# Half of a symmetric score matrix computed once and turned, with newly written instruction orders

## The chip, the cores and the metric

The kernel runs on one core of a Trainium2 chip. The metric is device time in microseconds, the median of three runs. A profile is one further execution, recorded by the hardware profiler.

## What is computed

32 graphs of 256 nodes with 128 features each, `adj` an integer matrix of 256x256 per graph. Four layers follow each other, each applied to `relu(layernorm(x))` and added to `x`: a transformer block (attention of 8 heads masked by `adj`, then a feed-forward net), a graph attention, a relational attention, a second graph attention with an ELU. The relational layer is the one whose arithmetic is changed:

```python
def _edge_scores(h, a_k):
    e = jnp.einsum('bid,bjd->bij', h * a_k[:, 0], h)
    return jax.nn.leaky_relu(e, negative_slope=LEAKY_SLOPE)
scores = jnp.where(adj == 1, e_0, NEG_INF)
scores = jnp.where(adj == 2, e_1, scores)
scores = jnp.where(adj == 3, e_2, scores)
scores = jnp.where(adj == 4, e_3, scores)
alpha = jax.nn.softmax(scores, axis=-1)
return jnp.einsum('bij,bjd->bid', alpha, h)
```

Each `e_k` is symmetric: element (i, j) is the sum over d of a_k[d] h[i, d] h[j, d]. `adj` is not symmetric.

## The kernel before

A graph's 256 rows are two tiles of 128 (T = 2). All work of a graph is cut into small functions, each for one engine (`scores_chunk`, `pick`, `leaky`, ...). Each takes a graph and waits on semaphores only for what it needs. The program is a software pipeline over passes t = -1 to 39. `run` calls, for every pass, one list of functions per engine, and each entry names its graph by a lag: `pick(at(6), 1)` in pass t works on graph t - 6. Passes below 6 use the list `beginning`, passes 6 to 31 `iteration`, later ones `ending`, and entries whose graph does not exist are skipped. A graph enters at lag 0 or 1 (`front`: layer norm, queries, keys, values) and leaves at lag 8 (`gat3`, ELU, store). Every engine works strictly in the order of its list, so a wait holds up all that stands behind it.

- Attention needs scores twice: `scores_chunk` (L1449, TensorE) feeds the row maxima `max_chunk` (L1055, VectorE); `turned_chunk` (L1477, L1479) gives the transposed scores, whose exponentials are `exps` (L701, ScalarE) and whose product with the values is `weigh_values` (L1494). Queries and keys go through DRAM (`store_parts`, `restack` on the sync queue).
- Relational layer: `scaled_heads` (L779, ScalarE) scales the turned rows by a_r. `rel_scores` (L1577) multiplies them by all rows, per relation two products of 128x256 in 32-bit floats. `relation` (L1147, VectorE) makes the mask adj == r + 1, and `pick` (L1160) copies the scores of that relation under the mask. After the fourth `pick` follow `leaky` (L788, ScalarE), `picked_max` (L1169), `probs`, `probs_turned` (L809), `layer_out` (L1603).
- L1345 is the helper of all transposes of 32-bit data on TensorE. L1539 is the second feed-forward product (`ffn_out`), eight products of 128 columns. L1204 is the first VectorE instruction of `elu_end`, once per graph at lag 8, and serves as the mark of a pass.
- The small TensorE results share three PSUM banks `small0` to `small2`. `USES` names the bank of each use, and `bank_free` makes TensorE wait until the use before it in the same bank has been read.

## Time and profile before

| | us |
|---|---|
| median of 3 runs (lowest, highest) | 870.68 (870.18, 872.74) |
| profiled execution, its own time | 872.07 |
| its span, first to last instruction | 870.3 |
| TensorE, ScalarE, VectorE, GpSimd busy | 803.3, 725.6, 704.7, 492.8 |
| mean granted TensorE clock | 0.964 |

The span is what the profile's rows add up to. The profiled execution's time is 1.8 us above it. "Busy" is the time in which an engine had an instruction under way.

### The profile page before, as it was taken

Reading aid. Unit: us, or ns where it says so; the run is one execution under the profiler, and the core shown is the slowest. Engines: PE = TensorE matmul, PEld = TensorE weight load, DVE = VectorE, ACT = ScalarE, POOL = GpSimd, SP = SyncE. Lnnn points to the kernel's source line nnn. Section 1 sums busy time; section 2 is a strip of 40 time slices with the busy share of each in tenths; the row PEclk is TensorE's granted clock in tenths of the full one; section 3 lists DMA queues with packets and bytes.
Section 4 is the critical chain, followed back from the end, with each engine's and each line's share of the span. In section 5 each row is a group of like instructions: output and inputs, shape, how many; then the busy total and the mean of one; then the engine's idle time right before and its main releaser. Section 6 shows DMA issues by size and latency. Waiting matters only on the chain.

```text
span 870.3 us, 23524 instructions
## 1 busy us (share of the span) xinstructions
PE 803.3 (92%) x6360; PEld 665.3 (76%) x6360; DVE 704.7 (81%) x3093; ACT 725.6 (83%) x1793; POOL 492.8 (57%) x1129
## 2 busy tenths in 40 slices
PE   3689999999999999999999999999999999997653
PEld 2356788888888888888888888888888888876442
DVE  3677788989888989889898888998898988856541
ACT  1257799999999999999999999999999998997642
POOL 3346566666666676676666666666766664444311
PEclk9589999999999999999999999999999999999885
DMA  4442222222232232223222222222222222000000
GB/s 114 112 131 73 78 67 70 63 75 81 80 81 65 78 80 73 68 68 72 63 81 81 81 73 70 78 74 69 66 75 62 81 57 61 9 8 7 8 6 12
DMA packets 91921, 57.63 MB, mean 66 GB/s; under 512 B 10896, under 2 KB 87696, under 8 KB 91792
## 3 DMA queue, kind: packets, MB, share of 16 engines
q1 hardware_dynamic: 90016, 55.29, 23.4%
q8 instruction: 53, 0.87, 0.5%
q10 hardware_dynamic: 1776, 0.85, 0.4%
q14 instruction: 76, 0.62, 0.3%
HBM read 39.07 MB, written 16.78 MB: 64 GB/s over the span
## 4 chain that ended last, share of the span: by engine, by line
PE 86%; issue 4%; DVE 3%; ACT 3%; DMA 1%; POOL 1%; SPq 1%; POOLq 0%; ACTq 0%
PE small L1345 13%; PE small L1577 12%; PE small L1603 10%; PE small L1539 7%; PE small L1527 6%; PE o_ps L1494 6%; PE s_ps L1449 6%; PE st_ps L1479 6%; PE st_ps L1477 6%; PE small L1553 4%; PE small L1426 3%; PE small L1436 2%; PE small L1516 2%; DMA bqkv_c<-in_L_gnn_bqkv_dram 1%; PE small L1414 1%
## 5 line engine op out<-in xcount | busy, mean ns | idle before, releaser
L1055 DVE CUSTOM_DVE_ANT_0 masked<-s_ps,pen 128x256 bf16<-128x256 f32 x512 | 192.4, 415 | 6.8 <-PE s_ps L1449 6.1
L701 ACT ACTIVATE pT<-st_ps 128x512 f32<-128x512 f32 x256 | 150.9, 602 | 6.9 <-PE st_ps L1479 6.4
L1577 PE MATMUL small<-hT_rel,hTa 128*128 128x256 f32 x512 | 129.8, 387 | 0.0
L1160 DVE COPY_PREDICATED u_rel<-rel_is,small 128x512 f32<-128x512 uint16 x128 | 93.3, 729 | 23.7 <-PE small L1577 16.4
L1577 PEld LDWEIGHTS small<-hT_rel,hTa 128*128 128x128 f32 x512 | 92.1, 195 | 9.8 <-DVE u_rel L1160 0.3
L1449 PE MATMUL s_ps<-ks,qs 96*128 96x256 bf16 x512 | 95.7, 278 | 3.3 <-DMA ks<-scratch_dram 2.1
L1479 PE MATMUL st_ps<-qs,ks 98*128 98x256 bf16 x512 | 98.5, 273 | 0.0
L1477 PE MATMUL st_ps<-pen,identb 128*128 128x512 bf16 x256 | 97.6, 381 | 0.0
L432 POOL TENSOR_SCALAR vareps_ln<-moments_ln 128x2 f32<-128x2 f32 x64 | 12.6, 197 | 139.9 <-DVE moments_ln L1011 139.9
L1479 PEld LDWEIGHTS st_ps<-qs,ks 98*128 98x128 bf16 x512 | 50.5, 99 | 34.2 <-issue 0.6
L1603 PE MATMUL small<-vals_gat,prT_gat 128*128 128x129 f32 x512 | 70.5, 281 | 2.4 <-ACT prT_gat L809 1.6
L1603 PEld LDWEIGHTS small<-vals_gat,prT_gat 128*128 128x128 f32 x512 | 65.3, 193 | 4.9 <-DVE u_rel L1160 2.0
L653 ACT ACTIVATE y_ln<-r,shift_ln,rstd_ln 128x128 f32<-128x128 f32 x128 | 56.0, 486 | 13.4 <-POOL shift_ln L441 13.3
L779 ACT ACTIVATE hTa<-hT_rel,rel_c 128x256 f32<-128x256 f32 x128 | 65.5, 514 | 0.0
L1449 PEld LDWEIGHTS s_ps<-ks,qs 96*128 96x128 bf16 x512 | 46.9, 99 | 23.4 <-issue 11.5
L1539 PE MATMUL small<-w2T,hid 128*128 128x128 f32 x512 | 62.6, 275 | 0.5 <-ACT hid L744 0.3
L1527 PE MATMUL small<-x1T,w1T 128*128 128x256 f32 x256 | 61.5, 380 | 0.7 <-ACT x1T L730 0.5
L1494 PE MATMUL o_ps<-pT,v_aug 128*32 128x256 f32 x1024 | 61.9, 382 | 0.0
L653 ACT ACTIVATE y_gat<-x,shift_gat,rstd_gat 128x128 f32<-128x128 f32 x128 | 56.0, 490 | 5.7 <-POOL shift_gat L441 5.7
L1539 PEld LDWEIGHTS small<-w2T,hid 128*128 128x128 f32 x512 | 59.7, 192 | 1.2 <-ACT hid L744 1.2
L798 ACT ACTIVATE pr_gat<-e_gat,nm_gat 128x256 f32<-128x256 f32 x128 | 58.0, 509 | 1.3 <-DVE nm_gat L1136 1.3
L767 ACT ACTIVATE u_gat<-small,vals_gat 128x256 f32<-128x256 f32 x128 | 53.1, 468 | 6.0 <-issue 3.1
(158 smaller groups left out, 2232.9 us busy)
## 6 DMA issues: line engine op xcount, KB each, us to landing
scratch_dram<-parts SPq DMA_DIRECT2D x32, 384.0 KB, 2.3
qs<-scratch_dram SPq DMA_DIRECT2D x192, 64.0 KB, 2.9
ks<-scratch_dram SPq DMA_DIRECT2D x192, 64.0 KB, 3.0
adj_i<-in_adj_dram SPq DMA_DIRECT2D x32, 256.0 KB, 2.8
x<-in_x_dram SPq DMA_DIRECT2D x32, 128.0 KB, 2.1
out_dram<-x SPq DMA_DIRECT2D x32, 128.0 KB, 1.8
hid<-in_L_gnn_W_dram ACTq DMA_DIRECT2D x2, 256.0 KB, 6.5
qs<-mT SPq DMA_DIRECT2D x32, 8.0 KB
```

Of the source, the lines that this page charges most:

```text
L653: act.activation(dst[:, t], src[:, t], ACT.Identity if name in ("ln1", "ln2") else ACT.Relu, scale=rstd_t[name][:, v, t:t + 1], bias=shift ...
L701: act.activation(pT[:, n % R_PT], st_ps[:, s % 2], ACT.Exp, scale=QK_SCALE).then_inc(exp_done, 1)
L1055: ins = dve.tensor_tensor_reduce(masked[:, t, i], s_ps[:, t, i], pen0[:, g.place(R_PEN0), t], -1.0, -LOWEST, ALU.add, ALU.min, mx[:, g.pla ...
L1345: return pe.transpose(dst, src, ident[:])
L1449: ins = pe.matmul(s_ps[:, t, i], qs[0:MROW, vs, h0 + i, t * P:(t + 1) * P], ks[0:MROW, vs, h0 + i, :], start=True, stop=True, skip_group_c ...
L1477: pe.matmul(st_ps[:, s % 2], identb[:], mask, start=True, stop=False, skip_group_check=True)
L1479: ins = pe.matmul(st_ps[:, s % 2, i], ks[0:KROWS, vs, h0 + i, t * P:(t + 1) * P], qs[0:KROWS, vs, h0 + i, :], start=False, stop=True, skip ...
L1494: ins = pe.matmul(o_ps[32 * j:32 * j + 32, half], v_aug[:, g.place(R_V), t, 4 * half + j], pT[:, n % R_PT, j % 2], start=(t == 0), stop=(t ...
L1527: ins = pe.matmul(bank(use)[:, i * N:(i + 1) * N], w1T[:, 2 * b + i], x1T[:, g.place(2)], start=True, stop=True)
L1539: ins = pe.matmul(bank("ffn_out")[:, t * P:(t + 1) * P], hid[:, g.place(R_HID), f, t * P:(t + 1) * P], w2T[:, f], start=(f == 0), stop=(f ...
L1577: ins = pe.matmul(bank(use)[:, t * N:(t + 1) * N], hTa[:, r, t * P:(t + 1) * P], hT_t["rel"][:, g.place(2)], start=True, stop=True)
L1603: ins = pe.matmul(bank(use)[:, t * N:t * N + 1 + D], prT_t[name][:, g.place(R_PRT), c, t * P:(t + 1) * P], v, start=(c == 0), stop=(c == T ...
```

## The change

**Arithmetic.** Of each relation's score matrix only three of the four 128x128 blocks are computed: the upper 128x256, and the lower right 128x128. The lower left block is the transpose of the upper right one. It is made once per graph, after the picks: `relations_back` (VectorE) writes the transposed lower left block of `adj` (turned by `adj_turned` on TensorE) over that block of `adj_b`, the masks of the relations are made from it, `pick` reads the upper right block of scores twice (`twice`), and `rel_back` turns the picked block on TensorE. `leaky` becomes three instructions, the third of which reads the turned block from PSUM.

**Rings.** `pen3` gets three buffers instead of one.

**Lags and orders.** One lag more (a graph leaves at lag 9, the store at 10), new banks, new `iteration` lists. `beginning` and `ending` are no longer repeated lists with lags. Each is one long list per engine that is run once: `beginning` stands for the first seven passes and names graphs 0, 1, 2, ... directly; `ending` stands for all after t = 30 and names graphs from the last backwards (`at(0)` is graph 31). 24 repeated passes remain.

```diff
+    ("gat3_probs", 9, 2), ("rel_back", 8, 0), ("hidden1", 6, 1), ("gat3_out", 9, 2), ("hidden0", 6, 0),
+    ("adj_turned", 7, 1), ("gat1_probs", 7, 1), ("ffn_out", 6, 0), ("neg_max", 4, 1), ("gat1_out", 7, 2),
...
-FIRST, LAST = -1, 8
+FIRST, LAST = 7, -1
...
         def run(beginning, iteration, ending):
+            beginning(Graph)
             for t in range(FIRST, B + LAST):
-                part = beginning if t < 6 else ending if t >= B else iteration
-                part(lambda lag: Graph(t - lag) if 0 <= t - lag < B else None)
+                iteration(lambda lag: Graph(t - lag) if 0 <= t - lag < B else None)
+            ending(lambda n: Graph(B - 1 - n))
...
                 act.wait_ge(rel_picked, g.done(RELS))
+                act.wait_ge(filled["rel_back"], g.done())
                 if g.has(1):
                     act.wait_ge(pr_done["rel"], g.past(1, 2))
-                act.activation(e_t["rel"][:], u_t["rel"][:, g.place(R_U)], ACT.Prelu, alpha=SLOPE).then_inc(leaky_done, 1)
+                u, e = u_t["rel"][:, g.place(R_U)], e_t["rel"]
+                act.activation(e[:, 0], u[:, 0], ACT.Prelu, alpha=SLOPE)
+                act.activation(e[:, 1, P:N], u[:, 1, P:N], ACT.Prelu, alpha=SLOPE)
+                act.activation(e[:, 1, 0:P], bank("rel_back")[:, 0:P], ACT.Prelu, alpha=SLOPE).then_inc(leaky_done, 1)
...
+                dve.wait_ge(filled["adj_turned"], g.done())
+                dve.wait_ge(edges_done, g.done())
+                dve.wait_ge(pen_ready[1], g.done())
+                dve.wait_ge(pen_ready[3], g.done())
+                dve.tensor_copy(adj_b[:, g.place(R_ADJ), 1, 0:P], bank("adj_turned")[:, :].bitcast(BF16)[:, 0:P])\
+                    .then_inc(emptied["adj_turned"], 1)
...
+                bank_free("adj_turned", g)
+                pe.wait_ge(adj_kept, g.done())
+                pe.transpose(bank("adj_turned")[:, :].bitcast(BF16)[:, 0:P], adj_b[:, g.place(R_ADJ), 1, 0:P], identb[:])\
+                    .then_inc(filled["adj_turned"], 1)
...
+                bank_free("rel_back", g)
+                pe.wait_ge(rel_picked, g.done(RELS))
+                turn(bank("rel_back")[:, 0:P], u_t["rel"][:, g.place(R_U), 1, 0:P]).then_inc(filled["rel_back"], 1)
...
-                for t in range(T):
-                    ins = pe.matmul(bank(use)[:, t * N:(t + 1) * N], hTa[:, r, t * P:(t + 1) * P],
-                                    hT_t["rel"][:, g.place(2)], start=True, stop=True)
-                ins.then_inc(rel_filled, 1)
+                h = hT_t["rel"][:, g.place(2)]
+                pe.matmul(bank(use)[:, 0:N], hTa[:, r, 0:P], h, start=True, stop=True)
+                pe.matmul(bank(use)[:, N:N + P], hTa[:, r, P:N], h[:, P:N], start=True, stop=True).then_inc(rel_filled, 1)
```

What it does to the order on TensorE at three places follows. First a repeated pass in the middle of the program, around the relational scores (`hTa`), before; `vals_gat` into `small` under L1345 is `gat_logits`, `gat_w` is `gat_values`.

```order
L1516 MATMUL small<-woT,ctxT 128x128 x2
L1577 MATMUL small<-hT_rel,hTa 128x256 x2
L1345 MATMUL small<-ident,y_gat 128x128 x2
...
L1553 MATMUL small<-gat_w,hT_gat 128x130 x2
L1577 MATMUL small<-hT_rel,hTa 128x256 x4
L1345 MATMUL small<-ident,vals_gat 128x128 x2
L1449 MATMUL s_ps<-ks,qs 128x256 x2
L1577 MATMUL small<-hT_rel,hTa 128x256 x2
```

The first three relations stand in one pass, the fourth behind a `gat_logits` and a score chunk of the next. The same place in the change, where L2362 and L2363 are the two products of `rel_scores`:

```order
L2362 MATMUL small<-hT_rel,hTa 128x256
L2363 MATMUL small<-hT_rel,hTa 128x128
L2244 MATMUL st_ps<-pen,identb 128x512
L2246 MATMUL st_ps<-qs,ks 128x256 x2
L2362 MATMUL small<-hT_rel,hTa 128x256
L2363 MATMUL small<-hT_rel,hTa 128x128
L2320 MATMUL small<-gat_w,hT_gat 128x130 x2
L2216 MATMUL s_ps<-ks,qs 128x256 x2
L2362 MATMUL small<-hT_rel,hTa 128x256
L2363 MATMUL small<-hT_rel,hTa 128x128
```

Each relation's second product is now of 128 columns, and all four relations of a graph stand in one pass, within 13 rows. Later in the same pass stand the two new transposes, of `u_rel` (`rel_back`) and of `adj_b` (`adj_turned`):

```order
L2112 MATMUL small<-ident,pr_gat 128x128 x4
L2112 MATMUL small<-ident,u_rel 128x128
L2294 MATMUL small<-x1T,w1T 128x256 x2
L2387 MATMUL small<-vals_gat,prT_gat 128x129 x4
L2294 MATMUL small<-x1T,w1T 128x256 x2
L2343 MATMUL small<-identb,adj_b 128x128
L2244 MATMUL st_ps<-pen,identb 128x512
```

`rel_back` now stands between `probs` of `gat3` (first row) and the first half of `hidden` (`w1T`), `adj_turned` behind the second half and directly ahead of the last part of the attention and `probs` of `gat1`.

Second, the start of the program before, from the first attention scores (`s_ps`) of graph 0 on; `mneg` is `neg_max`, and `y_front` begins the front of graph 2.

```order
L1449 MATMUL s_ps<-ks,qs 128x256 x4
L1436 MATMUL small<-wqkvT,hT_front 128x128 x2
L1449 MATMUL s_ps<-ks,qs 128x256 x12
L1345 MATMUL small<-ident,y_front 128x128 x2
L1426 MATMUL small<-hT_front,wqkvT 128x256 x2
L1459 MATMUL small<-identb,mneg 128x128 x2
...
L1449 MATMUL s_ps<-ks,qs 128x256 x4
L1477 MATMUL st_ps<-pen,identb 128x512
L1479 MATMUL st_ps<-qs,ks 128x256 x2
L1436 MATMUL small<-wqkvT,hT_front 128x128 x2
L1477 MATMUL st_ps<-pen,identb 128x512
L1479 MATMUL st_ps<-qs,ks 128x256 x2
```

Graph 2's front comes after all scores of graph 0, and its adjacency work (L1412 to L1416, at the line of dots) ahead of the scores of graph 1. The same place in the change:

```order
L2216 MATMUL s_ps<-ks,qs 128x256 x2
L2203 MATMUL small<-wqkvT,hT_front 128x128 x2
L2216 MATMUL s_ps<-ks,qs 128x256 x8
L2112 MATMUL small<-ident,y_front 128x128 x2
L2216 MATMUL s_ps<-ks,qs 128x256 x6
L2193 MATMUL small<-hT_front,wqkvT 128x256 x2
L2226 MATMUL small<-identb,mneg 128x128 x2
L2203 MATMUL small<-wqkvT,hT_front 128x128 x2
L2216 MATMUL s_ps<-ks,qs 128x256 x4
L2244 MATMUL st_ps<-pen,identb 128x512
L2246 MATMUL st_ps<-qs,ks 128x256 x2
L2244 MATMUL st_ps<-pen,identb 128x512
```

The turning of graph 2's front rows moves ahead of the last scores of graph 0, and its adjacency work has moved ahead of them all.

Third, the end of the program before, from the turning of graph 31's rows for the relational layer (`y_rel`) on.

```order
L1345 MATMUL small<-ident,y_rel 128x128 x2
...
L1577 MATMUL small<-hT_rel,hTa 128x256 x2
L1345 MATMUL small<-ident,vals_gat 128x128 x2
L1577 MATMUL small<-hT_rel,hTa 128x256 x6
...
L1603 MATMUL small<-vals_gat,prT_gat 128x129 x4
L1345 MATMUL small<-ident,pr_rel 128x128 x4
L1603 MATMUL small<-y_rel,prT_rel 128x129 x4
L1345 MATMUL small<-ident,y_gat 128x128 x2
L1553 MATMUL small<-gat_w,hT_gat 128x130 x2
L1345 MATMUL small<-ident,vals_gat 128x128 x2
L1345 MATMUL small<-ident,pr_gat 128x128 x4
L1603 MATMUL small<-vals_gat,prT_gat 128x129 x4
```

Graph 31's last layer stands alone behind everything. The same place in the change:

```order
L2112 MATMUL small<-ident,y_rel 128x128 x2
...
L2112 MATMUL small<-ident,u_rel 128x128
L2112 MATMUL small<-ident,pr_gat 128x128 x4
L2112 MATMUL small<-ident,pr_rel 128x128 x4
L2387 MATMUL small<-vals_gat,prT_gat 128x129 x4
L2387 MATMUL small<-y_rel,prT_rel 128x129 x4
L2112 MATMUL small<-ident,y_gat 128x128 x2
L2320 MATMUL small<-gat_w,hT_gat 128x130 x2
L2112 MATMUL small<-ident,vals_gat 128x128 x2
L2112 MATMUL small<-ident,pr_gat 128x128 x4
L2387 MATMUL small<-vals_gat,prT_gat 128x129 x4
```

The order is nearly the same: graph 31's last layer still stands alone behind everything, one transpose (`u_rel`) is new, and `probs` of the relational layer has moved ahead of graph 30's last `layer_out`.

## Rows read from the trace of the kernel before

**Rows 1.** Page: granted TensorE clock in 40 equal slices, in tenths

```profile
...
PEclk9589999999999999999999999999999999999885
```

**Rows 2.** Windows: length, busy PE, PEld, DVE, ACT, POOL (instructions), clock, DMA share, GB/s

```profile
...
0.00:88.00 88.00, 60.83 (x385) 41.29 (x385) 53.53 (x234) 36.44 (x81) 37.93 (x82) 0.86 0.41 108
88.00:118.10 30.10, 29.44 (x253) 23.20 (x253) 23.39 (x105) 24.09 (x57) 16.37 (x39) 1.00 0.31 75
118.10:691.60 573.50, 573.31 (x4754) 487.71 (x4753) 516.42 (x2307) 536.62 (x1345) 368.29 (x841) 1.00 0.27 74
...
708.50:733.60 25.10, 24.88 (x200) 20.15 (x200) 21.66 (x94) 22.76 (x57) 13.56 (x30) 1.00 0.20 55
733.60:757.10 23.50, 22.62 (x183) 18.26 (x182) 19.98 (x90) 20.73 (x51) 10.19 (x26) 1.00 0.03 8
757.10:780.30 23.20, 21.14 (x166) 16.76 (x165) 14.35 (x55) 20.56 (x51) 10.74 (x26) 1.00 0.03 8
780.30:804.00 23.70, 19.33 (x143) 16.19 (x143) 14.36 (x54) 18.46 (x45) 10.59 (x26) 0.93 0.02 7
804.00:826.00 22.00, 14.20 (x80) 11.13 (x79) 12.14 (x48) 13.74 (x34) 8.21 (x21) 0.84 0.03 7
826.00:846.10 20.10, 12.30 (x58) 9.76 (x58) 9.00 (x31) 9.71 (x24) 3.27 (x9) 0.83 0.02 7
846.10:870.30 24.20, 8.39 (x32) 6.23 (x32) 4.45 (x19) 6.03 (x14) 2.65 (x6) 0.54 0.04 11
```

**Rows 3.** Timeline of VectorE: pass marks of graphs 0 and 24

```profile
...
135.16 0.29 DVE L1204 TENSOR_SCALAR u_exp<-u_exp 128x256 f32<-128x256 f32 x1 [0.31 <-ACT u_exp L821]
...
708.52 0.28 DVE L1204 TENSOR_SCALAR u_exp<-u_exp 128x256 f32<-128x256 f32 x1
```

**Rows 4.** Chain that ended last, in one repeated pass

```profile
...
317.51 1.73 PE small L1577 x8
...
319.45 0.22 PE s_ps L1449 x2
...
325.35 1.79 PE small L1539 x16
...
327.57 0.44 PE small L1345 x4
328.01 0.11 PE small L1459 x2
```

**Rows 5.** Windows: one repeated pass

```profile
...
308.02:331.89 23.87, 23.87 (x200) 20.33 (x199) 21.30 (x96) 22.35 (x56) 15.26 (x36) 1.00 0.32 74
```

**Rows 6.** Waits from 142 to 690 us: total, times, longest

```profile
...
ACT o_sb L710 <- PE o_ps L1494: 18.3, 22, 0.8
...
ACT y_ln L653 <- POOL shift_ln L441: 6.8, 23, 0.3
```

**Rows 7.** Groups by shape, ScalarE: busy, mean ns

```profile
...
L788 ACT ACTIVATE e_rel<-u_rel 128x512 f32<-128x512 f32 x32 | 21.0, 656 | 0.0
```

**Rows 8.** Timeline of ScalarE in a repeated pass: start, length

```profile
...
312.68 0.40 ACT L670 ACTIVATE hT_gat<-small 128x256 f32<-128x256 f32 x1
312.95 0.41 ACT L690 ACTIVATE v_aug<-small 128x256 f32<-128x256 f32 x1
313.21 0.54 ACT L779 ACTIVATE hTa<-hT_rel,rel_c 128x256 f32<-128x256 f32 x1
```

**Rows 9.** Groups by shape, VectorE: a copy of 128x128

```profile
...
L971 DVE COPY gat_w<-s_ps 128x128 f32<-128x128 f32 x1 | 0.3, 291 | 1.8 <-PE st_ps L1345 1.8
```

**Rows 10.** Timeline of TensorE, start of the program

```profile
...
28.02 0.69 PE L1345 MATMUL small<-ident,y_front 128*128 128x128 f32 x2 [4.25 <-DVE gat_w L982]
```

**Rows 11.** Chain that ended last, start of the program

```profile
...
42.52 3.20 DMA ks<-scratch_dram
```

**Rows 12.** Timeline of TensorE, last but one round of the end

```profile
...
832.77 0.41 PE L1345 MATMUL small<-ident,y_rel 128*128 128x128 f32 x2 [3.25 <-ACT y_rel L653]
...
847.12 0.66 PE L1345 MATMUL small<-ident,pr_rel 128*128 128x128 f32 x4 [1.94 <-DVE u_elu L1209]
```

More of the change, by code:

```diff
@@ L564, in beginning @@
+                x1_offset(at(4))
                 h_offset(at(1))
                 scales("front", at(0))
[L566 to L585 removed]
@@ new lines, in ending @@
+                values0(at(0))
+                turned("gat1", at(4))
+                scaled_heads(at(5), 2)
+                gat_logits("gat3", at(6))
+                scaled_heads(at(5), 3)
+                normalise("ln1", at(3))
+                gat_values("gat1", at(4))
+                probs("gat3", at(6))
+                tail_turned(at(3))
+                gat_logits("gat1", at(4))
+                probs_turned("gat3", at(6))
+                leaky(at(5))
+                hidden(at(3), 1)
@@ new lines, in ending @@
+                gat_logits("gat3", at(3))
+                turned("gat1", at(1))
+                scaled_heads(at(2), 2)
+                scaled_heads(at(2), 3)
+                normalise("ln1", at(0))
+                gat_values("gat1", at(1))
+                probs("gat3", at(3))
+                tail_turned(at(0))
+                gat_logits("gat1", at(1))
+                leaky(at(2))
+                probs_turned("gat3", at(3))
+                hidden(at(0), 1)
+                probs("gat1", at(1))
@@ L1650, in ending @@
-                hidden(at(5), 1)
-                turned_chunk(at(4), 6)
                 hidden(at(5), 0)
+                adj_turned(at(6))
                 layer_out("gat3", at(8))
@@ new lines, in ending @@
+                gat_logits(1, at(4))
+                turned_chunk(at(2), 3)
+                probs("gat3", at(6))
+                rel_back(at(5))
+                hidden(at(3), 1)
+                layer_out("gat3", at(6))
+                scores_chunk(at(1), 7)
+                adj_turned(at(4))
+                hidden(at(3), 0)
+                probs("gat1", at(4))
+                turned_chunk(at(2), 4)
+                ffn_out(at(3))
+                layer_out("gat1", at(4))
+                turned_chunk(at(2), 5)
@@ new lines, in ending @@
+                hidden(at(2), 0)
+                adj_turned(at(3))
+                layer_out("gat3", at(5))
+                probs("gat1", at(3))
+                ffn_out(at(2))
+                neg_max(at(0))
+                layer_out("gat1", at(3))
+                probs("rel", at(4))
+                turned_chunk(at(1), 6)
+                turned_chunk(at(1), 7)
+                layer_out("rel", at(4))
+                weigh_values(at(1))
+                turned_chunk(at(0), 0)
+                turned_chunk(at(0), 1)
@@ new lines, in ending @@
+                gat_logits(3, at(2))
+                rel_scores(at(1), 0)
+                rel_scores(at(1), 1)
+                rel_scores(at(1), 2)
+                gat_values(1, at(0))
+                rel_scores(at(1), 3)
+                gat_logits(1, at(0))
+                probs("gat3", at(2))
+                rel_back(at(1))
+                layer_out("gat3", at(2))
+                adj_turned(at(0))
+                probs("gat1", at(0))
+                probs("rel", at(1))
+                layer_out("gat1", at(0))
```

1670 lines of the change are left out of this document (1339 added, 331 removed), and 2 rows, old and new, of the table USES.

## Prediction

> **What bounds the kernel now.** Start with the windows, cut where the pass marks stand. From 118 to 692 us TensorE is busy 573.3 of 573.5 us at full clock, ScalarE 536.6 and VectorE 516.4 [rows 1, 2]. Next the timeline gives the pass: graph 0's mark is at 135.16, graph 24's at 708.52, so 24 passes take 573.4 us, 23.89 each [rows 3]. The chain that ended last runs through TensorE back to back in such a pass [rows 4], and in it ScalarE is busy 22.35 and VectorE 21.30 of 23.87 us [rows 5]. The waits there are short and lie on the other engines [rows 6]. So in the middle a pass costs what TensorE's work costs, and the reader should see that ScalarE has only 1.5 us of air.
>
> The ends are different. Up to 88 us TensorE is busy 60.8 us, at a clock of 0.86 of full speed. After 708.5 us the passes last 25.1, 23.5, 23.2, 23.7, 22.0, 20.1 and 24.2 us although TensorE is busy only 24.9, 22.6, 21.1, 19.3, 14.2, 12.3 and 8.4 of them [rows 2]. There the fixed order and the latency from step to step decide. About 16% of the span belongs to the first stretch and the last four.
>
> **The change, part by part.** *Scores.* Eight instructions of two relations, that is four products of 256 columns, take 1.73 us in the chain, 0.433 each; the 16 instructions of `ffn_out`, eight products of 128 columns in the same data type, take 1.79 us, 0.224 each [rows 4]. One of each relation's two products shrinks from the one to the other: 4 x 0.209 = 0.84 us per pass. *New on TensorE:* `rel_back` is one transpose of 32-bit data, 0.11 us (four take 0.44), `adj_turned` one of bf16, 0.06 to 0.11 (two take 0.11) [rows 4]. I take 0.22 for both. Left are 0.62 us per pass, 23.87 - 0.62 = 23.25.
>
> By the Trainium skill, "TensorE: Matmul & The Clock Gate", Part 4, a transpose in a kernel takes about 275 ns, which would make the two 0.55 us and the pass 23.6. The trace does not agree where transposes stand among other work: four took 0.44 us together.
>
> *ScalarE.* `leaky` was one instruction of 512 columns, 0.66 us alone [rows 7]. It becomes 256 + 128 + 128. Plain copies of 256 columns start 0.27 and 0.26 us after one another [rows 8], which by length would make the three 0.53, no more than before. The dear bound is that each costs what the isolated rows show, 0.4 us: 1.2, or 0.5 to 0.6 more. I take +0.15, nearer to the first, since the three stand back to back: 22.5 us per pass. That is below 23.25, so it hides behind TensorE, with 0.75 us of air left where there were 1.5. If that cover is gone, ScalarE sets the pace (first rival).
>
> *VectorE.* `relations_back` is a copy of 128x128 out of PSUM; the like took 0.29 us alone [rows 9], between 0.15 and 0.3. `pick` still writes 128x512. 21.3 + 0.25 = 21.55, hidden behind 23.25.
>
> *New waits.* TensorE waits at `rel_back` for the fourth `pick`. Behind it stand `hidden`, then the last layer of the oldest graph. Between the fourth scores and `rel_back` stand eight transposes (0.88 us), two score chunks (0.44) and a turned chunk [rows 4], against a pick and what VectorE does ahead of it. Next, `adj_turned` fills bank 1, and `probs` of `gat1` needs that bank: TensorE must wait until VectorE has come to `relations_back`, behind two score maxima and a reciprocal, with one turned chunk between. ScalarE waits at `leaky` for `rel_back`. None of this can be read from the trace. Bounds: nothing, and the 0.8 us that ScalarE waits at most at `copy_o` each pass, 22 times [rows 6]. I take 0.2 us per pass on TensorE. The pass is then 23.45 us, 0.42 less. Times 24: **10 us**, bounds 0 and 15 (0.62 x 24).
>
> *Rings and the longer lag* move buffers, not work; the DMA share is a quarter to a third in the middle [rows 2], and I cost them at nothing. GpSimd has 8.6 us of air per pass [rows 5].
>
> *Beginning.* The list for graphs 0 to 4 keeps the same work in another order. It cannot be there before the late weights, which hold TensorE until 28.02 us, after 4.25 us of waiting [rows 10], nor can graph 1's scores start before its stacked keys have landed, 42.5 + 3.2 = 45.7 us [rows 11]; the chain through `part2`, `part3` and the DRAM is the same. After that passes were stretched only by their order: up to 88 us the busiest engine had 27 us of air [rows 2], part of it ahead of the first weights, part latency. I take 8 us back here, some 30% of it, 2 more up to graph 0's mark at 135 us, where the rows show no air on TensorE after 118 and 0.7 us before: **10 us**, bounds 2 and 18 (two thirds of that air).
>
> *Ending.* For each pass after 708.5 us I take the time between the busiest engine's work and the old length, TensorE's less 0.6: 23.3, 21.9, 21.0, 20.4, 20.2, 19.1, 23.9 = 149.8 us for 161.8. The first four are near ScalarE's 22.8, 20.7, 20.6 and 18.5 busy us [rows 2], as a free order can pack them, though each still has to follow the one before. The last three are the chains of the last graphs. There TensorE waited 3.25 us for the normalised rows and 1.94 us for the previous graph's ELU [rows 12]; the second is a matter of order and can go, the first is not. `rel_back` and the wait for it add about 0.6 us to each such chain, the smaller scores take about 0.8 off. Graph 31's last layer stands alone as before, so of the last 24.2 us nothing but 0.3 goes. **12 us**, bounds 5 and 19; the low bound leaves the four packed passes with half of their gain.
>
> *Sum.* 10 + 10 + 12 = 32 us off the profiled span of 870.3, so 838.3 and 840.1 for that execution. The median stood 1.4 us below it: 870.7 - 32 = **838.5 us**.
>
> **The rivals.**
>
> *ScalarE or the hops between engines hold the pass.* ScalarE needs 22.35 + 0.15 and had 1.5 us of waits per pass that it may keep, at `copy_o` and the layer norms [rows 5, 6]: 24.0 us. Then the middle gives nothing and costs 24 x 0.1 = 3 us; with the ends -22 the time is about 851. For it: three engines within 2 us of each other. Against it: the waits need not survive a new order. By the Trainium skill, "ScalarE: Activation LUTs", Rules for kernel authors, an ACTIVATE costs about 0.3 us beside its length, so that two more would add 0.6 us and this rival would come to 24.45 us per pass and 862. The back-to-back copies at 0.27 us speak against it.
>
> *The ends give little.* If latency and not order sets them, the beginning gives 2, the ending 5, the middle 10: 854. For it: the last three passes are chains, and the start waits on the same DMA. Against it: 23.2 and 23.7 us passes with no engine above 21.2 busy.
>
> *Slower: TensorE stalls each pass at the new turns.* The place is `rel_back` or `probs` of `gat1`, where TensorE stands still for a VectorE that comes there late in its own order. The stall decides once it exceeds 0.62 us plus what the ends give, 22/24 = 0.92: above 1.5 us per pass. At 2.2 us the time is 870.7 + 24 x 1.58 - 22 = 887. For it: TensorE never waited in the middle before, so every new wait is paid in full. Against it: VectorE has 1.7 us of air per pass (23.25 - 21.55).
>
> *Everything packs.* All high bounds: 15 + 18 + 19 = 52, 819.
>
> **How the numbers follow.** Forecast (826 to 846) 0.62; pace held by ScalarE or hops 0.13; ends give little 0.12; slower 0.05; packs better than 826 0.08. The range takes in the forecast, most of the first two rivals and the better part of the last: 820 to 857. A measurement of this kernel tells about 0.3% (2.6 us) from no change. Slower by more has the stall's 0.05; within it 0.03, from a stall near 1.5 us; faster 0.92.
>
> **What would show it.** In the middle: marks 23.3 to 23.6 us apart, TensorE busy all of it, `rel_scores` products at 0.43 and 0.22 us, ScalarE near 22.5. If a wait on TensorE at L2112 or at `probs` for VectorE stands in the list with 24 entries, the turn costs. Graph 0's mark near 125 us (it stands at the first pass with a last layer), and the stretch from graph 24's mark to the end near 150 us. I am wrong if the middle gives over 15 or under 5 us, or if the ends together give under 10: then order was not what held them.

## The result and the profile after

| | before | after |
|---|---|---|
| median of the runs beside each other | 870.95 us | 866.74 us |
| ratio, 95% interval | | 0.9937 [0.9923, 0.9952] |
| profiled span | 870.3 us | 864.5 us |

The kernel became 0.6% faster, where 3.7% were forecast. Where the forecast's three terms came out is read from VectorE's timeline after, at the same pass marks as in [rows 3]:

```profile
135.37 0.29 DVE L1662 TENSOR_SCALAR u_exp<-u_exp 128x256 f32<-128x256 f32 x1 [0.22 <-ACT u_exp L987]
...
706.35 0.29 DVE L1662 TENSOR_SCALAR u_exp<-u_exp 128x256 f32<-128x256 f32 x1
```

| term | forecast | measured |
|---|---|---|
| up to graph 0's mark | -10 | 135.16 to 135.37: +0.2 |
| 24 middle passes | -10 | 573.36 to 570.98: -2.4 |
| from graph 24's mark to the end | -12 | 161.8 to 158.2: -3.6 |

These three are read from one profiled execution of each kernel and add up to the 5.8 us between their spans; the medians are 4.2 us apart. The first term varies from execution to execution: in the trace of end_passes (below), whose beginning is the same as after's, graph 0's mark stands at 133.74 us, 1.6 us earlier. So +0.2 means no gain that one trace can show, and not more.

One pass in the middle (length, then busy us of PE, PEld, DVE, ACT, POOL; compare [rows 5]), and, from the same view, the beginning and the end (compare [rows 2]):

```profile
325.63:349.42 23.79, 23.79 (x203) 19.89 (x202) 21.47 (x98) 22.39 (x59) 15.73 (x35) 1.00 0.26 74
```
```profile
0.00:88.00 88.00, 61.89 (x382) 41.97 (x382) 54.44 (x235) 35.44 (x80) 37.59 (x82) 1.00 0.42 107
...
706.35:729.81 23.46, 23.40 (x197) 19.33 (x196) 20.71 (x90) 22.45 (x58) 12.67 (x30) 1.00 0.26 65
729.81:752.83 23.02, 22.86 (x191) 18.42 (x189) 20.21 (x90) 21.14 (x54) 11.63 (x28) 1.00 0.04 11
752.83:775.66 22.83, 21.61 (x174) 17.03 (x173) 13.97 (x56) 21.33 (x55) 11.15 (x27) 1.00 0.03 7
775.66:797.88 22.22, 18.45 (x145) 14.46 (x144) 14.32 (x56) 17.90 (x47) 10.17 (x26) 1.00 0.03 7
797.88:820.36 22.48, 14.84 (x83) 11.93 (x81) 12.42 (x47) 14.05 (x36) 7.29 (x19) 0.77 0.02 7
820.36:847.31 26.95, 14.49 (x73) 12.03 (x71) 10.35 (x38) 11.58 (x28) 4.55 (x13) 0.78 0.02 5
847.31:864.50 17.19, 5.67 (x20) 4.02 (x20) 2.76 (x11) 4.61 (x11) 2.05 (x4) 0.50 0.05 15
```

The clock of 1.00 in the first 88 us is not what TensorE ran at there; the last section shows why.

TensorE reads as busy all of the pass, 23.79 of 23.79, as before. That is misleading: the ends of matmuls are modelled, and a matmul that stands in line for its weights counts as busy. The loss shows in two other views. First the chain that ended last, in one pass, against [rows 4]:

```profile
342.81 0.21 PE small L2362
343.03 0.22 PE small L2363 x2
...
345.11 0.96 PE small L2294 x4
346.07 1.06 PE small L2387 x8
347.13 0.86 PE small L2294 x4
347.99 0.06 PE small L2343
...
349.02 1.97 PE small L2306 x16
```

The half product (L2363) and the adjacency's turn (L2343) cost what was forecast. But the same 16 instructions of `ffn_out` (L2306) take 1.97 us where they took 1.79, and of two equal `hidden` steps (L2294) one takes 0.96 and one 0.86. The waits over the middle (142 to 690 us: total, times, longest) name what is late. Here are TensorE's weight loads after, and then before:

```profile
PEld small L2387 <- ACT prT_gat L975: 6.4, 21, 0.3
PEld small L2112 <- DVE adj_b L1595: 3.4, 21, 0.2
PEld small L2306 <- ACT hid L906: 3.2, 21, 0.2
PEld small L2387 <- ACT prT_rel L975: 3.2, 21, 0.2
```
```profile
PEld small L1436 <- DVE ctx_n L1093: 3.6, 23, 0.2
```

After, 16.2 us in 21 passes, 0.77 us each; before, 3.6 in 23, 0.16 each. TensorE waits 0.6 us more per pass for single results of ScalarE and VectorE. full_scores (below), which has the new order with the old arithmetic, has three of the four waits too, so they come with the order:

```profile
PEld small L2292 <- ACT hid L906: 6.7, 22, 0.3
PEld small L2374 <- ACT prT_gat L971: 6.5, 21, 0.3
PEld small L2374 <- ACT prT_rel L971: 3.2, 21, 0.2
```

In the timeline of the weight loads three of the four lie in one stretch, in which gat3's and gat1's turned probabilities are used (the fourth, for `prT_rel`, is 4 us later):

```profile
345.97 0.97 PEld L2387 LDWEIGHTS small<-vals_gat,prT_gat 128*128 128x128 f32 x8 [0.30 <-ACT prT_gat L975]
...
348.37 0.42 PEld L2112 LDWEIGHTS small<-ident,pr_gat 128*128 128x128 f32 x4 [0.16 <-DVE adj_b L1595]
348.94 1.86 PEld L2306 LDWEIGHTS small<-w2T,hid 128*128 128x128 f32 x16 [0.15 <-ACT hid L906]
```

### The profile page after: what moved, and what is told of

Read it like the earlier page. It is cut to its first block, busy times and chain, and to the rows that moved or that the text cites. A ratio compares the mean times of both kernels' runs of the same rounds, so it can differ in the third digit from the quotient of the medians.

```text
span 864.5 us, 23875 instructions
## 1 busy us (share of the span) xinstructions
PE 799.8 (93%) x6424; PEld 653.1 (76%) x6424; DVE 706.6 (82%) x3125; ACT 727.1 (84%) x1857; POOL 498.7 (58%) x1129
## 4 chain that ended last, share of the span: by engine, by line
PE 84%; DVE 5%; issue 5%; ACT 4%; POOL 1%; DMA 1%; SPq 0%; POOLq 0%; DVEq 0%; ACTq 0%
PE small L2112 13%; PE small L2387 10%; PE small L2306 7%; PE o_ps L2261 6%; PE small L2294 6%; PE small L2362 6%; PE s_ps L2216 6%; PE st_ps L2246 6%; PE st_ps L2244 6%; PE small L2193 4%; PE small L2320 3%; PE small L2363 3%; PE small L2203 2%; PE small L2283 2%; PE small L2179 1%
## 5 line engine op out<-in xcount | busy, mean ns | idle before, releaser
L2216 PE MATMUL s_ps<-ks,qs 96*128 96x256 bf16 x512 | 98.6, 278 | 1.1 <-DVE mx L1501 1.0
L2362 PE MATMUL small<-hT_rel,hTa 128*128 128x256 f32 x256 | 80.4, 396 | 1.0 <-ACT vals_gat L916 0.5
L2387 PE MATMUL small<-vals_gat,prT_gat 128*128 128x129 f32 x512 | 72.7, 285 | 1.6 <-ACT prT_gat L975 1.6
L603 POOL TENSOR_TENSOR x<-u_elu,x 128x256 f32<-128x256 f32 x32 | 23.3, 728 | 82.4 <-DVE u_elu L1667 82.4
L941 ACT ACTIVATE hTa<-hT_rel,rel_c 128x256 f32<-128x256 f32 x128 | 68.6, 543 | 0.1
L2294 PE MATMUL small<-x1T,w1T 128*128 128x256 f32 x256 | 67.7, 390 | 0.6 <-ACT u_gat L929 0.5
L964 ACT ACTIVATE pr_gat<-e_gat,nm_gat 128x256 f32<-128x256 f32 x128 | 61.7, 565 | 3.6 <-DVE nm_gat L1582 3.5
L2306 PE MATMUL small<-w2T,hid 128*128 128x128 f32 x512 | 64.5, 279 | 0.1
L2306 PEld LDWEIGHTS small<-w2T,hid 128*128 128x128 f32 x512 | 59.6, 192 | 4.4 <-ACT hid L906 3.9
L2216 PEld LDWEIGHTS s_ps<-ks,qs 96*128 96x128 bf16 x512 | 49.7, 99 | 13.5 <-DVE mx L1501 4.6
L929 ACT ACTIVATE u_gat<-small,vals_gat 128x256 f32<-128x256 f32 x128 | 56.1, 512 | 4.0 <-PE small L2112 2.0
L906 ACT ACTIVATE hid<-small,b_c 128x256 f32<-128x256 f32 x128 | 55.4, 502 | 1.9 <-PE small L2294 1.7
```

The costliest lines, as they stand in the source:

```text
L2216: ins = pe.matmul(s_ps[:, t, i], qs[0:MROW, vs, h0 + i, t * P:(t + 1) * P], ks[0:MROW, vs, h0 + i, :], start=True, stop=True, skip_group_c ...
L2294: ins = pe.matmul(bank(use)[:, i * N:(i + 1) * N], w1T[:, 2 * b + i], x1T[:, g.place(2)], start=True, stop=True)
L2306: ins = pe.matmul(bank("ffn_out")[:, t * P:(t + 1) * P], hid[:, g.place(R_HID), f, t * P:(t + 1) * P], w2T[:, f], start=(f == 0), stop=(f ...
L2362: pe.matmul(bank(use)[:, 0:N], hTa[:, r, 0:P], h, start=True, stop=True)
L2387: ins = pe.matmul(bank(use)[:, t * N:t * N + 1 + D], prT_t[name][:, g.place(R_PRT), c, t * P:(t + 1) * P], v, start=(c == 0), stop=(c == T ...
```

## An account that closes

I split each pass into work and lateness from the starts in TensorE's timeline, over the 20 passes from graph 1's mark to graph 21's. The least time from one start to the next is, for each form of matmul, the same in all 20 kernels (0.215 us for 128x256 f32, 0.11 for 128x128 f32, 0.055 for bf16 of that size). The forms' values times their counts are "work", so kernels with the same instructions have the same work by definition. The rest of the pass is "late". (Passes are means over these 20. Before's contain two that are longer, by 0.55 us together; its others are 23.87. With the median time between starts in place of the least, before has 23.54 of work and 0.36 late, after 22.92 and 0.86: the split itself is uncertain by some 0.1 us.)

| kernel | pass | work | late |
|---|---|---|---|
| before | 23.90 | 23.48 | 0.42 |
| full_scores (new order, old arithmetic) | 24.58 | 23.48 | 1.09 |
| half_old_order (old order, new arithmetic) | 26.74 | 22.79 | 3.95 |
| **after** | 23.78 | 22.79 | 0.99 |
| begin_passes, end_passes, scores_first | 23.80 | 22.79 | 1.01 |
| less_scaling | 23.76 | 22.79 | 0.96 |
| pool_head_2 | 23.78 | 22.79 | 0.99 |
| swap_split, combined | 23.89 | 22.79 | 1.09 |
| act_swap | 23.97 | 22.79 | 1.18 |
| leaky_split | 24.08 | 22.79 | 1.29 |
| pool_head, swap_pool | 24.17, 24.28 | 22.79 | 1.38, 1.49 |
| turn_early, combined_2 | 24.32, 24.62 | 22.79 | 1.52, 1.83 |
| half_old_2 | 26.10 | 22.79 | 3.31 |

The change took 0.69 us of work out of a pass and put 0.57 us of lateness in (0.62 and 0.50 by the medians). These are two separate effects, and the first experiments part them.

## Experiments

All ratios are to the kernel before, run beside them; after itself stands at 0.9937. Marks and passes are from each kernel's one trace.

### The two halves of the change

full_scores keeps the new orders and computes all four blocks of the scores again; half_old_order keeps the passes of before and takes the arithmetic, with what it needs (`pen3` in three buffers and made two passes earlier, `leaky` two places earlier in ScalarE's list); begin_passes and end_passes replace the free beginning or ending by passes of the new list.

```diff
# full_scores, rel_scores; rel_back, adj_turned, relations_back and the split of leaky are taken out too
-                h = hT_t["rel"][:, g.place(2)]
-                pe.matmul(bank(use)[:, 0:N], hTa[:, r, 0:P], h, start=True, stop=True)
-                pe.matmul(bank(use)[:, N:N + P], hTa[:, r, P:N], h[:, P:N], start=True, stop=True).then_inc(rel_filled, 1)
+                for t in range(T):
+                    ins = pe.matmul(bank(use)[:, t * N:(t + 1) * N], hTa[:, r, t * P:(t + 1) * P],
+                                    hT_t["rel"][:, g.place(2)], start=True, stop=True)
+                ins.then_inc(rel_filled, 1)
```

> The changed kernel with its orders, lags and rings, but all four blocks of each relation's scores computed, without the two new transposes, the copy of the masks and the split of leaky. This puts 0.84 - 0.17 = 0.67 us of work per pass back on TensorE. Theory A (a ring of waits through ScalarE holds the pass at 23.79 us and TensorE has about 0.6 us of hidden stalls in it): the pass stays at 23.8 to 24.0 us and the time at 866 to 872 us. Rival B (TensorE's own work sets the pass, something else on it became dearer): the pass grows by 0.67 to 24.45 us and the time to about 882 us.

> The kernel before with its passes and lists, and only the arithmetic of the change put into them (three blocks, two transposes, split leaky, pen3 with three buffers and made at lag 5, leaky two places earlier in ScalarE's list). Theory A: the same ring stands in this order too, and the pass falls little, to 23.6 to 23.9 us, the time to 864 to 872 us. Rival B: the pass falls by 0.6 us to 23.25 and the time to about 851 us.

> The changed kernel, whose free beginning is replaced by seven more passes of the iteration list (the weights' work moved to where it can stand). If the free beginning is worth what was forecast, the time grows by 10 us to about 877; if the first passes are held by the chain from graph to graph and not by the order, by under 4 us, to 867 to 871.

> The changed kernel, whose free ending is replaced by further passes of the iteration list until all graphs are through. If the free ending is worth the 12 us that were forecast, the time grows to about 879; the traces show 3.6 us between the two kernels from graph 24's mark to the end, which would make it about 870.

Measured: full_scores 887.27 us (1.0179 [1.0161, 1.0196]); half_old_order 962.59 (1.1043 [1.1026, 1.1060]); begin_passes 893.49 (1.0257 [1.0237, 1.0276]); end_passes 869.73 (0.9973 [0.9959, 0.9988]).

- In the new order the arithmetic is worth 0.79 us a pass (marks 24.57 apart in full_scores, 23.78 after) and 2.4% of the time. My theory that a ring of waits through ScalarE swallows TensorE's saving fell: the saving arrives in full, although ScalarE's `leaky` is one instruction again in full_scores.
- With the old arithmetic the new order is slower than the old one by 0.7 us a pass. What the arithmetic gives, the order takes away. That is the main finding.
- In the old order the pass has 3.5 us more of late starts than before, and both of my expectations for it (under 24 us a pass) missed. Its waits (142 to 690 us):

```profile
PEld small L1373 <- DVE adj_b L1161: 36.1, 20, 2.1
PE small L1373 <- DVE adj_b L1161: 32.3, 20, 1.9
```

  TensorE's weight loads stand 1.8 us a pass (at most 2.1) in front of the bank that VectorE has yet to empty of the turned adjacency. The next two waits of its list are 0.9 us a pass for `u_rel` and 0.6 for `u_gat`. This is the mechanism of the prediction's slower rival. It is real in an order that isn't made for it; in the order of the change 0.16 us of it is left.
- The free ending is worth 3.0 us of the median over passes of the same list. The profiled spans are only 0.8 us apart, but in that execution of end_passes graph 0's mark came 1.6 us earlier; from graph 24's mark to the end it takes 160.3 us where after takes 158.2. The free beginning is worth 26 us over passes of the new list (graph 0's mark 135.4, not 161.5), far more than either expectation, but nothing over the beginning that the kernel had.

### Can the late starts be given back?

Each kernel of this group changes steps of the middle passes of after. The first three take aim at ScalarE, the fourth is the old order once more with the turns spread out.

```diff
# act_swap, ScalarE's list
-                exps(at(5), 4)
                 probs_turned("gat3", at(9))
+                exps(at(5), 4)
```
```diff
# pool_head, GpSimd's list; ScalarE leaves out r = 3. swap_pool: both edits
                 scales("gat1", at(6))
+                pool_head(at(7))
                 x_offset(at(2))
```
```diff
# half_old_2, TensorE's list; relations_back, rel_back and leaky are moved likewise
+                adj_turned(at(5))
                 gat_logits(3, at(7))
```

> The changed kernel with one step of ScalarE's list moved: the last exps of a graph stand behind, not ahead of, the copy of gat3's turned probabilities to SBUF, for which TensorE waits with loaded work behind it. Theory 'local hops' (the missing gain went into TensorE's waits for single results of ScalarE, about 6.4 us over the trace for prT_gat): the copy lands about 0.5 us earlier, those waits shrink, the pass goes from 23.79 to 23.5-23.7 us, the time to 860-865 us. Rival 'TensorE's own work is all of the pass' (no hop matters): pass 23.79, time 867 us. Rival 'ScalarE has no slack in this stretch, so what is put back is late next': the wait moves to the users of exps, pass 23.8-24.0.

> The changed kernel with one of ScalarE's four scalings of hT by a relation's column put on GpSimd, which is busy 15.7 of 23.8 us: ScalarE has about 0.5 us less in each pass. Theory 'local hops': ScalarE works without a gap in the stretch where TensorE waits for it, so all its results there come earlier, the pass falls to 23.3-23.6 us, the time to 855-863 us. Rival 'TensorE's own work is all of the pass': 23.79 and 867 us. Rival 'GpSimd's shifts come late' (y_rel already waits for GpSimd's shift 0.8 us in each pass): pass 23.8-24.3, 867-880 us.

> Both edits together: the exps behind the copy, and one scaling on GpSimd. Theory 'local hops': pass 23.2-23.5 us, time 852-860 us, the waits of weight loads for prT_gat and hid gone from the list. Rival 'TensorE's own work': 23.79 and 867 us. Rival 'GpSimd late': no better than the scaling on GpSimd alone.

> The passes of the kernel before with the symmetric arithmetic, but the steps of the new turns spread out: the mask and relations_back go ahead of a graph's pick on VectorE, the adjacency's turn stands later on TensorE, rel_back behind the second hidden product, leaky behind hidden on ScalarE. Theory 'the place of the new turns is what costs' (in the old order TensorE waited 32 us for adj_b and 36 us for weights over the trace, pass 26.68): pass 23.3-24.3 us, time 850-880 us. Rival 'the turned half costs TensorE its waits wherever it stands in the old order': pass above 25.5 us, time above 925 us.

Measured: act_swap 870.74 us (0.9980 [0.9969, 0.9991]); pool_head 875.91 (1.0039 [1.0024, 1.0053]); swap_pool 877.39 (1.0064 [1.0044, 1.0084]); half_old_2 941.87 (1.0795 [1.0775, 1.0815]). None of the passes and times of the theory "local hops" came. In act_swap TensorE's wait for `prT_gat` is gone from the list, but the exps now stand ahead of leaky and `hid`, and TensorE waits there, for `hid` and the next bank. In pool_head GpSimd's 0.9 us stands ahead of the scales of ln1, and ScalarE waits for those:

```profile
ACT y_ln L837 <- POOL shift_ln L494: 16.4, 33, 1.0
...
PEld small L2412 <- ACT prT_gat L997: 6.5, 21, 0.3
```

half_old_2 gets back 0.64 us of 3.5, and its pass (26.10 us) and time lie where the rival had them: the place of the turns matters, but these four moves don't do it, and whether others would is not shown.

### One wait filled, and the first scores earlier

```diff
# filler, TensorE's list; scores_chunk(at(3), 0) leaves its place behind turn_rows("front_turned", ...)
                 adj_turned(at(7))
+                scores_chunk(at(3), 0)
```
```diff
# leaky_split, ScalarE's list
-                leaky(at(8))
+                leaky(at(8), "turned")
...
                 elu_exp(at(9))
+                leaky(at(8), "upper")
```

four_moves is both with act_swap's and a fourth: the front layer's `normalise` and its turn stand where ScalarE waits for GpSimd's shift. scores_first puts `adj_both` of graphs 1 and 2 in the beginning behind graph 0's scores.

> The changed kernel where, in the middle passes, ScalarE does only the turned block's leaky ReLU (0.2 us) at leaky's old place and the two other pieces (0.5 us) behind elu_exp; VectorE's picked_max follows them. Theory 'a crossing chain' (in each pass the chain runs on TensorE through the relation scores and the logits, then about 4.7 us on ScalarE from gat3's turned probabilities over leaky, hidden, probs and hidden again, then on TensorE from ffn_out): 0.5 us less on ScalarE inside that stretch gives back most of the 0.59 us of TensorE's lost starts that lie behind hid and gat1's probs: pass 23.4-23.65, time 857-863 us. That the two pieces on the chain lengthened it is then where part of the gain went. Rival 'ScalarE's whole work sets the pass' (work moved, none removed): 23.79, 867 us. Rival 'what is put back is late next' (relation maxima behind the pieces): 23.8-24.1.

> The changed kernel where TensorE's next score chunk stands between the adjacency's turn and gat1's turned probabilities, which reuse the turn's PSUM bank and wait for VectorE's copy of it (0.16 us a pass). Theory 'a crossing chain': that wait is filled with work that stood later; up to 0.2 us a pass, 23.6-23.75, time 862-866 us. Rival 'a wait filled there opens again at the next result of ScalarE' (hid is the later one): 23.79, 867 us.

> Four moves together in the middle passes: leaky's two upper pieces behind elu_exp, the score chunk between the adjacency's turn and gat1's probabilities, the exps behind gat3's copied probabilities, and the front layer's normalise and its turn put into the 0.8 us in which ScalarE waits for GpSimd's shift. Theory 'a crossing chain': ScalarE's stretch is shorter by 1.0 us and its idle 0.8 us is used, TensorE's lost starts go from 0.75 to 0.2 us a pass: pass 23.2-23.4, time 852-858 us, TensorE then bound by its own work of 23.2. Rival 'ScalarE's whole work and GpSimd's shift set the pass': 23.7-23.9, 865-869 us.

> The changed kernel where, in the beginning, the adjacency work of graphs 1 and 2 no longer stands ahead of graph 0's score chunks on TensorE and VectorE. The first chunk is then at 33 us, not 36. Theory 'the late first scores are what the beginning lost': the mark of graph 0 comes 2.5-4 us earlier (131.5-133), time 863-864.5 us. Rival 'the beginning is paced by the handovers between a graph's score chunks and VectorE's maxima, 19 to 20 us a graph': the lead is lost by the third graph, mark 135.0-135.6, 867 us.

Measured: leaky_split 872.24 us (1.0007 [0.9997, 1.0018]); filler 973.37 (1.1168 [1.1140, 1.1196]); four_moves 977.53 (1.1224 [1.1177, 1.1270]); scores_first 865.55 (0.9932 [0.9918, 0.9945]).

filler cost 12% for one step of 0.22 us. Its waits say why:

```profile
PEld s_ps L2216 <- DMA ks<-scratch_dram: 69.1, 20, 5.2
```

The chunk reads stacked keys that come through DRAM. In after the last of their twelve DMAs is issued at 347.8 us and takes some 3 us to land, and TensorE reads the first at 353.0. The last two issues on SP's queue:

```profile
347.29 0.43 SPq L362 DMA_DIRECT2D qs<-scratch_dram  x1
347.76 0.43 SPq L363 DMA_DIRECT2D ks<-scratch_dram  x1
```

Moved to 347.9, the chunk stops everything behind it until the keys are there, and the next graph's keys then start late too: a wait of 3.5 us on TensorE each pass. (The granted clock fell too, to 0.96 of full between 142 and 690 us, where after has 1.00; that is part of the 12%.) A step that costs its engine nothing extra can carry a deadline that no engine's list shows. four_moves contains it, so it says nothing on its other moves. leaky_split took ScalarE's two pieces off the stretch, but `hid` then waited for TensorE (6.5 us in 22), so nothing came earlier, and the relation layer's probabilities came later: late starts 1.29.

scores_first has graph 0's first chunk at 31.3 us, not 35.8, yet its mark is at 135.07, not 135.37. The lead was down to 1.1 us at graph 1's first scores (45.8 us) and 0.3 at graph 2's (59.1); the 0.3 left is less than the 1.6 us by which the mark varies. So the late scores were not what the beginning lost; the rival (handovers pace it) stands, though which one of them does is not shown.

### Is it ScalarE?

less_scaling leaves out one of ScalarE's four scalings: relation 3's scores are made from relation 2's scaled rows, so it does not compute the reference's function. The other three kernels move steps.

```diff
# less_scaling
-                if g is None:
+                if g is None or r == RELS - 1:
```
```diff
# pool_head_2, GpSimd's list
                 scales("ln1", at(5))
+                pool_head(at(7))
```

swap_split is act_swap with leaky_split; combined is pool_head_2 with those two and with scores_first.

> The changed kernel with one of ScalarE's four scalings in each graph left out (relation 3's scores are made from relation 2's scaled heads, so part of the computation is another). TensorE, VectorE and GpSimd do what they did. Theory 'ScalarE's run sets the pass' (from the first exps at 333.6 to hid at 349 us it has no gap, and hands to TensorE, which hands back at the next first exps): 0.40 to 0.48 us less in that run, pass 23.35-23.5, time 856-861 us. Rival 'TensorE's own work and short hops set it': 23.7-23.8, 865-867 us.

> The changed kernel with the exps behind gat3's copied probabilities and leaky's two upper pieces behind elu_exp. Theory 'ScalarE's run sets the pass, and each of the two moves alone only put the wait on the other step': TensorE's waits for gat3's probabilities and for hid both go, pass 23.4-23.6, time 857-862 us. Rival 'what is put back is late next' (the relation maxima and the relation layer's probabilities, already 0.16 us later with the pieces moved alone): 23.9-24.2, 870-876 us.

> The changed kernel with one scaling on GpSimd as before, but behind the ln1 scales in GpSimd's list, so that ScalarE's y_ln no longer waits for them. Theory 'ScalarE's run sets the pass': as less_scaling, 23.35-23.55, time 857-862 us. Rival 'TensorE waits for the scaling instead' (it ends about 0.2 us before TensorE's relation 3 product): 23.7-24.0, 865-872 us.

> Scaling on GpSimd behind the ln1 scales, exps behind gat3's probabilities, leaky's upper pieces behind elu_exp, and the beginning with graph 0's scores first. Theory 'ScalarE's run sets the pass': pass 23.2-23.45, time 852-859 us, faster than both kernels. Rival 'put back is late next': 23.7-24.1, 865-873 us.

Measured: less_scaling 866.18 us (0.9931 [0.9917, 0.9944]); swap_split 868.23 (0.9961 [0.9948, 0.9975]); pool_head_2 866.47 (0.9933 [0.9920, 0.9947]); combined 868.21 (0.9956 [0.9941, 0.9971]). One pass of less_scaling, whose marks are mostly 23.73 apart:

```profile
325.27:349.01 23.74, 23.74 (x203) 19.88 (x202) 21.48 (x98) 22.17 (x58) 15.72 (x35) 1.00 0.26 77
```

An instruction less on ScalarE in each pass changed the pass by 0.05 us. So ScalarE's amount of work does not set it: the forecast of 23.35 to 23.5 us fell. The waits on TensorE are still there, 6.4 us for `prT_gat`, 3.2 for `hid`. But this run says less of ScalarE's order. The scaling left out stood ahead of `vals_gat`, and there ScalarE now waits for TensorE; the run of steps behind, up to `hid`, has no gap, as in after. Of ScalarE's timeline in less_scaling:

```profile
342.05 0.39 ACT L916 ACTIVATE vals_gat<-small 128x260 f32<-128x260 f32 x1 [0.18 <-PE small L2320]
...
344.36 0.60 ACT L863 ACTIVATE pT<-st_ps 128x512 f32<-128x512 f32 x1
344.84 0.61 ACT L975 ACTIVATE prT_gat<-small 128x512 f32<-128x512 f32 x1
...
345.98 0.86 ACT L906 ACTIVATE hid<-small,b_c 128x256 f32<-128x256 f32 x2
```

The copy `prT_gat` stands right behind the `exps` in ScalarE's queue, and act_swap, which puts it ahead of them, made its wait go. For `hid` it is otherwise: in leaky_split and swap_split less work stands ahead of it, in leaky_split it waits for TensorE, and TensorE's wait for it stays (3.3 us in both). swap_split has neither the wait for `prT_gat` nor act_swap's longer one for `hid`, and still 1.09 us late a pass. So the stretch is bound by what goes to and fro between the two engines, partly by ScalarE's order; which part weighs what is not shown.

### The last wait, and all together

```diff
# turn_early, TensorE's list
                 layer_out("gat3", at(9))
+                adj_turned(at(7))
                 hidden(at(6), 0)
-                adj_turned(at(7))
```

On VectorE `relations_back`, the copy of the turned block, moves ahead of `elu_recip`. combined_2 is this with pool_head_2, act_swap, scores_first and `leaky`'s upper pieces one place further back than in leaky_split.

> The changed kernel where the adjacency's turn stands ahead of hidden's second part on TensorE, and VectorE's copy back ahead of elu_recip, in the middle passes. Theory 'TensorE's work plus its short waits is the pass': TensorE no longer waits 0.16 us for the copy, pass 23.6-23.7, time 863-865 us; if the turn itself waits for hid to leave the bank, no gain (23.75-23.85). Rival 'something outside these waits sets the pass': 23.79, 867 us, with the wait gone.

> All moves that each took a wait away: scaling on GpSimd behind the ln1 scales, exps behind gat3's probabilities, leaky's upper pieces behind gat1's copied probabilities, the adjacency's turn ahead of hidden's second part, graph 0's scores first. Theory 'TensorE's work plus its short waits is the pass': TensorE's lost starts fall from 0.75 to about 0.3 us, pass 23.3-23.5, time 853-859 us. Rival 'VectorE's run to the relation maxima and copies sets the pass, and puts new waits in their place': 23.7-24.0, 865-872 us.

Measured: turn_early 879.18 us (1.0079 [1.0061, 1.0096]); combined_2 886.27 (1.0158 [1.0138, 1.0179]). The wait for the copy is gone, and this one stands in its place, as the expectation's second half had it: the turn needs the bank that `hid` has not left.

```profile
PEld small L2343 <- ACT hid L906: 8.0, 22, 0.4
```

`hidden`'s second part, `ffn_out` and all behind them move back with it. In combined_2 VectorE's `r` also waits 14.0 us for GpSimd's `x1b`. Of eleven kernels with steps moved by hand in the middle of after, none has a shorter pass than after's 23.78 us.

## Why the prediction was wrong

The measured 866.7 us is 28 us above the forecast and above the range's upper bound of 857. Both signs that the prediction named for being wrong came: the middle gave under 5 us, the ends together under 10.

- **What bounds the middle: right in the main.** A pass costs TensorE's work and what TensorE waits. full_scores shows it from one side (0.69 us more work, 0.79 longer), less_scaling from the other. But "TensorE never waited in the middle before" was a misreading: the busy row hid 0.42 us of late starts a pass, and the list of waits had 3.6 us of TensorE's weight loads for `ctx_n`.
- **The arithmetic: right.** Forecast 0.84 less and 0.22 more, 0.62 net; the account has 0.69. A half product's two instructions take 0.22 us where the full one's take 0.43, `rel_back` takes 0.11, `adj_turned` 0.06; the forecast took 0.22 for the two.
- **"I take 0.2 us per pass on TensorE": the step that failed in the middle.** Measured 0.57 (late starts; 0.50 by the medians), 0.61 (weight loads' waits). I looked for new waits only at the two new turns. One of them is there, 0.16 us at the turned adjacency's bank. The other three, for `prT_gat`, `hid` and `prT_rel`, stand at steps whose work the change leaves as it was and whose order it rewrites, and they stand in full_scores too. So the middle gave 2.4 us for 10.
- **ScalarE: the pieces right, the rival's mechanism half shown.** The three pieces start 0.31 and 0.20 us apart, and the next starts 0.16 behind, 0.67 in all, +0.15 over the 0.52 of before. Its time of 24.0 us a pass is nearest to what came, 23.79, but ScalarE's amount of work doesn't hold it (less_scaling), so the nearness is luck. The hops part of that rival is what the waits show, as TensorE's waits for single results.
- **Beginning, 10 us: failed whole (+0.2).** "After that passes were stretched only by their order", with 30% of the air taken back: up to 88 us TensorE had done 382 instructions, where it had done 385 [rows 2]. A freely written list found no more air. The step took idle time as room for order without a chain that shows it. scores_first shows that 4.6 us at one place are worth nothing that can be told at the mark (0.3 us). The share of the span that the prediction gave to the first stretch and the last four, 16%, is also too small: they are 178 of 870 us, a fifth. No term was taken from it.
- **Ending, 12 us: measured 3.6.** Forecast for the seven passes 23.3, 21.9, 21.0, 20.4, 20.2, 19.1, 23.9; the windows above show 23.5, 23.0, 22.8, 22.2, 22.5, 27.0, 17.2. The granted clock does not tell them apart: the share missing from full, times the length of the stretch, comes to 19.7 us behind 780 us before and behind 798 us after. That the last graphs' chains decide the end is my reading of the waits, no run cuts them. The 1.94 us wait of [rows 12] that I called "a matter of order" came back as others, in TensorE's timeline of after:

```profile
828.93 0.66 PE L2112 MATMUL small<-ident,y_gat 128*128 128x128 f32 x2 [5.14 <-ACT y_gat L815]
...
841.30 0.63 PE L2112 MATMUL small<-ident,pr_rel 128*128 128x128 f32 x4 [2.22 <-ACT pr_rel L964]
...
855.59 1.08 PE L2112 MATMUL small<-ident,pr_gat 128*128 128x128 f32 x4 [2.82 <-ACT pr_gat L964]
```

- **"The ends give little"** (854) had the right side of the ends but not their size, -3.4 together for -7, and the middle's 10 in it. **The slower rival** was real in the old order (26.74 us a pass), and the new one avoids it.

What stays open: why each move of one step left the late starts equal or higher. The runs show that neither ScalarE's amount of work nor any single wait sets the rest. A ring over TensorE, ScalarE, VectorE and three shared banks fits, but no run cuts it. Nor is it shown what paces the beginning and the end, where 19 of the 26 us lie that the profiled spans fell short of the forecast.

## To carry to other kernels

Where one engine bounds a pass, split it into work (least start-to-start time of each form, times the count) and late starts; busy time hides the second. When a change brings a new order along, cost the order by itself: old arithmetic in the new order, and the reverse; here they were worth +0.7 and -0.8 us a pass. Do not take idle time as a gain of a freer order unless a chain shows which step it would let start earlier.

## What the runs showed of the hardware

- The least time between two starts of TensorE is the same in all 20 kernels: 0.215 us for 128x256 f32, 0.11 for 128x128 f32, 0.055 for 128x128 bf16, in passes with 0.42 to 3.95 us of late starts. A transpose on TensorE starts its successor as soon as a product of the same size does (0.11 us in f32, 0.055 in bf16).
- Up to about 50 us TensorE runs at the lower of its two levels (1.2 and 2.4 GHz) in after, though the page's clock row shows 9 from the first slice on. The adjacency's 128x256 product is followed by the next start after 0.22 us at 30 us, and after 0.12 in a middle pass at 332 us:

```profile
30.11 0.42 PE L2179 MATMUL small<-edge_b,identb 128*128 128x256 bf16 x1
30.33 0.42 PE L2181 MATMUL small<-identb,edge_b 128*128 128x128 bf16 x2
```
```profile
332.41 0.28 PE L2179 MATMUL small<-edge_b,identb 128*128 128x256 bf16 x1
332.53 0.28 PE L2181 MATMUL small<-identb,edge_b 128*128 128x128 bf16 x2
```

```profile
32.00:38.00 6.00, 3.45 (x31) 2.36 (x32) 4.76 (x21) 1.14 (x3) 4.87 (x9) 1.00 0.46 142
39.00:48.00 9.00, 7.10 (x25) 4.31 (x26) 5.76 (x29) 1.44 (x3) 3.40 (x7) 0.50 0.53 125
```

  So before and after both reached the full clock at 49 to 51 us, and end_passes, which had it for some microseconds earlier, has its graph 0 mark 1.6 us earlier. That the clock is the cause of those 1.6 us is not shown.
